# A macaron layer on one core: expert results weighed before they are turned, turned by DMA, with ScalarE normalising and fp16 products at the end

## The edit

- A pair's result is multiplied by its weights in VectorE straight from PSUM, still with channels in partitions. The weights of a routing are written to DRAM and read back for each pair, the same row into all 128 partitions (`weights_write`, `weights_read`).
- The two fp16 halves are then turned by a transposing DMA (`turn_y` on the sync engine), for all pairs but the last; that pair keeps the copy and the turn in TensorE (`turn_last`).
- The normalising of both kinds of layer norm, from the fifth chunk on for the expert layers, moves from VectorE to ScalarE (scale and bias; a small VectorE instruction makes the bias).
- In the last two phases (16 units) the second products are three fp16 ones, for which ScalarE and VectorE split the gelu's result into halves (`high`, `h_parts`).
- The orders of all engines' work are set anew.

```diff
-    WIDE = {0: (0, 1, 2, 3), ..., 5: (0, 1, 2, 3), 6: (0, 1, 2, 3), 7: (0, 1, 2, 3)}
+    WIDE = {0: (0, 1, 2, 3), ..., 5: (0, 1, 2, 3)}
...
+            def weights_write(r):
+                sp.wait_ge(top_found, r + 1)
+                sp.dma_start(weights_d[r], top[0:GB * E * len(ROUTED[r]), :]).then_inc(weights_out, 16)
+            def weights_read(k):
...
+                sp.wait_ge(weights_out, 16 * (r + 1))
+                if k >= W_RING:
+                    sp.wait_ge(y_weighed, k - W_RING + 1)
...
+                sp.dma_start(w_all[:, k % W_RING, :, :], src.broadcast_to([P, GB, 2 * CAP])).then_inc(weights_in[k % W_RING], 16)
+            def turn_y(yp):
+                wait_results(sp.wait_ge, yp)
+                if yp >= PAIRS:
+                    sp.wait_ge(scattered, (yp // PAIRS) * GB)
+                sp.dma_start_transpose(out=ys[:, yp % PAIRS, :, :, :].rearrange("p a b c -> p (a b) c"),
+                                       in_=yx[:, yp % 2, :, :, :].rearrange("p a b s -> p (a b s)")).then_inc(y_back[yp % 2], 16)
...
+            def normalise(tiles, r, shifts, z):
+                for t in range(CT):
+                    last = nc.scalar.activation(z[:, t, :], x[:, tiles.start + t, :], ACT.Identity, bias=shifts[:, t:t + 1],
+                                                scale=r[:, t:t + 1])
+                return last
...
             def y_weigh(yp):
-                p, i = divmod(yp, PAIRS)
-                dve.wait_ge(y_turned, yp + 1)
-                dve.wait_ge(topk_read, phases_placed(p))
+                if yp < LAST:
+                    dve.wait_ge(down_done, 2 * yp + 2)
+                    dve.wait_ge(weights_in[yp % W_RING], 16 * (yp // W_RING + 1))
+                else:
+                    dve.wait_ge(y_turned, 1)
...
+                if yp < LAST:
+                    nc.vector.scalar_tensor_tensor(yf[:, yp % 2, :, :].rearrange("p b s -> p (b s)"), y_ps(yp),
+                                                   wide_scale[:, :] if wide(2 * yp) else Y_SCALE,
+                                                   w_all[:, yp % W_RING, :, :].rearrange("p b s -> p (b s)"),
+                                                   ALU.mult, ALU.mult).then_inc(y_weighed, 1)
...
             def down(n, j):
...
-                    if e % 2 == 0:
-                        hold(y_copied, n // 2)
+                    if e % 2 == 0 and n >= 2:
+                        hold(y_weighed, n // 2)
...
-            def turn_y(yp):
-                hold(y_copied, yp + 1)
-                turn_bank_free()
+            def turn_last():
+                hold(y_copied, 1)
+                hold(gelu_done, UNITS - 1)
                 for b in range(GB):
-                    last = nc.tensor.transpose(turn_ps[:, b * P:(b + 1) * P], yt[:, yp % 2, b, :, :].rearrange("p a s -> p (a s)"), ident[:, :])
+                    last = nc.tensor.transpose(last_ps[:, b * P:(b + 1) * P], yt[:, b, :], ident[:, :])
...
             def scatter(sb_):
                 p = sb_ // GB
                 hold(onehot_ready, sb_ + 1)
-                wait_results(hold, PAIRS * p + PAIRS - 1)
+                wait_turned(hold, PAIRS * p + PAIRS - 1)
```

More of the change, by code:

```diff
@@ L184, in macaron_kernel @@
         xin = sb("xin", [P, RING, GB * 2, P], FP16)
[L185 to L188, removed]
+        w_all = sb("w_all", [P, W_RING, GB, 2 * CAP])
+        yt = sb("yt", [P, GB, 2 * CAP])
+        yf = sb("yf", [P, 2, GB, P])
+        yx = sb("yx", [P, 2, 2, GB, 2 * CAP], FP16)
+        ys = sb("ys", [P, PAIRS, 2, GB, C], FP16)
+        weights_d = [nc.dram_tensor(f"weights{r}", [len(phases) * GB * E, CAP], FP32, kind="Internal").ap()
+                     for r, phases in enumerate(ROUTED)]
         rows_d = [nc.dram_tensor(f"rows{p}", [GB * T, 2 * C], FP16, kind="Internal").ap() for p in range(NPH)]
@@ L219, in macaron_kernel @@
         ln_var, ln_rstd, normed, xn_ready = sem("ln_var"), sem("ln_rstd"), sem("normed"), sem("xn_ready")
+        shifted, shifted_a = sem("shifted"), sem("shifted_a")
         xn_high, xn_high_act, xn_ready_dve = sem("xn_high"), sem("xn_high_act"), sem("xn_ready_dve")
+        weights_out, weights_in = sem("weights_out"), [sem(f"weights_in{k}") for k in range(W_RING)]
         rows_out = [sem(f"rows_out{k}") for k in range(NPH)]
@@ L232, in macaron_kernel @@
         y_turned, y_weighed, y_high, y_split = sem("y_turned"), sem("y_weighed"), sem("y_high"), sem("y_split")
+        y_back = [sem(f"y_back{k}") for k in range(2)]
         y_split_dve, scattered, x_updated, out_sent = sem("y_split_dve"), sem("scattered"), sem("x_updated"), sem("out_sent")
@@ L259, in turned_uses, with halves_of, wait_turned @@
         def turned_uses(c):
-            return (c - 4) // 2 + 1
+            return (c - PRE) // 2 + 1
+        def halves_of(yp):
+            return yx[:, yp % 2, :, :, :] if yp < LAST else ys[:, yp % PAIRS, :, :, :]
+        def wait_turned(wait, yp):
+            for k in range(2):
+                if yp >= k:
+                    wait(y_back[k], 16 * ((yp - k) // 2 + 1))
         block = ctx.enter_context(nc.Block())
@@ L314, in _ @@
                 sp.dma_start(dst[:, :], src.rearrange("(c a) -> c a", a=1)).then_inc(att_in, 16)
-            for c in range(4):
+            for c in range(PRE):
                 rows_write(c)
+            weights_write(0)
+            weights_read(0)
+            weights_read(1)
+            weights_read(2)
+            weights_read(3)
             turn_in(0)
+            turn_in(1)
             xn_turn_dma(4)
+            weights_read(4)
             rows_write(4)
-            turn_in(1)
+            turn_in(2)
@@ L343, in _ @@
+            turn_in(11)
+            turn_y(8)
+            xn_turn_dma(9)
             rows_write(9)
-            xn_turn_dma(9)
+            turn_in(12)
+            weights_read(13)
+            turn_y(9)
+            turn_in(13)
+            weights_read(14)
             rows_write(10)
             xn_turn_dma(10)
+            turn_in(14)
+            turn_y(10)
+            weights_read(15)
+            rows_write(11)
             xn_turn_dma(11)
-            rows_write(11)
+            turn_in(15)
@@ L349, in _ @@
+            turn_y(11)
+            turn_y(12)
+            turn_y(13)
+            turn_y(14)
+            weights_write(2)
+            turn_y(15)
+            weights_read(16)
+            weights_read(17)
+            weights_read(18)
+            weights_read(19)
             turn_in(16)
             turn_in(17)
-            turn_in(18)
+            xn_turn_dma(12)
             rows_write(12)
-            xn_turn_dma(12)
+            weights_read(20)
             xn_turn_dma(13)
             rows_write(13)
+            turn_in(18)
@@ L365, in _ @@
+            turn_y(20)
             turn_in(24)
+            x_write(0)
+            weights_read(25)
             turn_in(25)
-            x_write(0)
+            turn_y(21)
+            weights_read(26)
             turn_in(26)
+            turn_y(22)
+            weights_read(27)
             turn_in(27)
+            weights_read(28)
+            turn_y(23)
+            weights_read(29)
             turn_in(28)
+            turn_y(24)
+            turn_y(25)
             x_write(1)
             turn_in(29)
+            weights_read(30)
@@ L422, in y_low @@
                 pool.wait_ge(y_high, yp + 1)
-                hi, lo = (ys[:, part, :, yp % PAIRS, :] for part in range(2))
+                hi, lo = (halves_of(yp)[:, part, :, :] for part in range(2))
                 nc.gpsimd.tensor_tensor(lo, yf[:, yp % 2, :, :], hi, ALU.subtract).then_inc(y_split, 1)
@@ L465, in _ @@
             fetch(7, 3)
+            rstd_of_att(0)
+            rstd_of_att(1)
             fetch(8, 0)
@@ L613, in xt_copy @@
                     act.wait_ge(scored, c - 1)
-                bank = SUMS if c in (1, 3) else TURN
+                bank = SUMS if c in (1, 3) else ATT
                 nc.scalar.copy(xt[:, c % 2, :, :, :],
@@ L713, in _ @@
             tables(ACT.Gelu)
+            w2_high_part(0)
+            w2_high_part(1)
+            w2_high_part(2)
+            w2_high_part(3)
+            gelu(0)
+            gelu(1)
+            ffn_norm(4)
             xn_high_cast(4)
-            gelu(0)
+            ffn_norm(5)
             xn_high_cast(5)
-            gelu(1)
-            y_copy(0)
-            xn_high_cast(6)
             gelu(2)
             y_high_copy(0)
+            gelu(3)
+            ffn_norm(6)
+            xn_high_cast(6)
@@ L794, in _ @@
+            ffn_norm(9)
             xn_high_cast(9)
             y_high_copy(8)
+            att_norm(2)
+            gelu(20)
+            zt_copy(2)
+            att_norm(3)
+            bt_make(2)
+            gelu(21)
+            zt_copy(3)
+            y_high_copy(9)
+            gelu(22)
+            bt_make(3)
+            ffn_norm(10)
+            xn_high_cast(10)
+            gelu(23)
+            y_high_copy(10)
             gelu(24)
```

(268 more changed lines are left out.)

705 lines of the change are left out of this document (336 added, 369 removed).

## The computation

```python
def ffn(x, gate_w, w1, w2):                      # 16 sequences, T = 256, C = 128, E = 8, cap = 64
    probs = softmax(x @ gate_w)
    top_p, top_idx = top_k(probs.T, cap)         # per sequence and expert
    xin = x[top_idx]
    y = (gelu(xin @ w1[e]) @ w2[e]) * top_p
    return zeros.at[top_idx].add(y)

def attn(x, W_in, b_in, log_A, B_vec, C, D):
    b = (x @ W_in + b_in) * B_vec
    h[t] = -exp(log_A) * h[t - 1] + b[t]
    return h @ C + x * D

x = x + 0.5 * ffn(layernorm(x))
x = x + attn(layernorm(x))
x = x + 0.5 * ffn(layernorm(x))
```

## Where the time went without the edit

| | before |
|---|---|
| median of 3 runs | 341.95 us (341.66 to 344.87) |
| the profiled execution | 342.11 us, span 340.3 us |
| busy: TensorE (PE) | 284.3 us, 84% |
| busy: VectorE (DVE) | 228.4 us, 67% |
| busy: ScalarE (ACT) | 159.6 us, 47% |
| busy: GpSimd (POOL) | 179.1 us, 53% |
| chain that ended last: PE's share | 72% |

### Profiler output for the unedited kernel

How to read it: one execution, slowest core, us unless ns; L and a number is a source line. 1 busy time by engine, 2 the same in 40 slices (tenths; PEclk the granted TensorE clock), 3 DMA queues, 4 the chain that set the end, 5 groups by cost and what they waited for, 6 DMA issues and landing times.

```text
span 340.3 us, 6493 instructions
## 1 busy us (share of the span) xinstructions
PE 284.3 (84%) x2338; PEld 242.2 (71%) x2338; DVE 228.4 (67%) x819; ACT 159.6 (47%) x201; POOL 179.1 (53%) x181
## 2 busy tenths in 40 slices
PE   0240019988999999999997798999999999999994
PEld 0240007767878879798886577888888888888884
DVE  5959897878767788779399888788498470111213
ACT  1588404546642551555644213454853263365051
POOL 4700288787217877841020078888634787781140
PEclk9999999999999999999999989999999999999999
DMA  6984026973403345445300022588520363741022
GB/s 209 340 217 122 10 69 143 190 154 87 94 7 80 85 99 75 101 97 128 79 2 2 0 71 71 65 200 192 119 34 25 86 147 77 148 101 40 0 64 62
DMA packets 70495, 33.13 MB, mean 97 GB/s; under 512 B 49600, under 2 KB 66368, under 8 KB 70464
## 3 DMA queue, kind: packets, MB, share of 16 engines
q1 hardware_dynamic: 66368, 24.33, 31.5%
q0 software_dynamic: 4096, 8.40, 10.3%
HBM read 14.88 MB, written 6.29 MB: 62 GB/s over the span
## 4 chain that ended last, share of the span: by engine, by line
PE 72%; issue 9%; SPq 7%; POOL 4%; DMA 4%; ACT 2%; DVE 1%; DVEq 0%; POOLq 0%; ACTq 0%
PE ps L1551 30%; PE ps L1531 22%; PE ps L1573 7%; PE ps L1563 4%; SPq L309 4%; POOL fetched L417 3%; PE ps L1621 3%; PE ps L1622 2%; PE ps L1611 2%; DMA fetched<-rows,places 1%; DMA xin<-fetched 1%; ACT yt L661 1%; DMA rows<-xn 1%; SPq L310 1%; PE ps L1603 1%
## 5 line engine op out<-in xcount | busy, mean ns | idle before, releaser
L417 POOL DMA_INDIRECT fetched<-rows,places x128 | 130.8, 1022 | 90.9 <-DVE places L1099 56.6
L1551 PE MATMUL ps<-hf,w2f 128*128 128x256 f32 x512 | 130.5, 383 | 2.5 <-ACT yt L661 1.4
L1531 PE MATMUL ps<-xin,w1s 128*128 128x256 f16 x768 | 103.8, 277 | 11.4 <-DMA xin<-fetched 11.4
L647 ACT ACTIVATE hf<-ps,gelu_scale 128x1024 f32<-128x1024 f32 x64 | 71.1, 1113 | 75.5 <-PE ps L1531 59.9
L1551 PEld LDWEIGHTS ps<-hf,w2f 128*128 128x128 f32 x512 | 88.7, 190 | 13.2 <-ACT hf L647 2.1
L1531 PEld LDWEIGHTS ps<-xin,w1s 128*128 128x128 f16 x768 | 75.1, 99 | 31.9 <-DMA xin<-fetched 12.0
L1139 DVE TENSOR_TENSOR yf<-ps,top_s 128x512 f32<-128x512 f32 x32 | 22.0, 688 | 37.1 <-PE ps L1563 35.0
L661 ACT ACTIVATE yt<-ps,wide_scale 128x512 f32<-128x512 f32 x32 | 21.9, 684 | 32.8 <-PE ps L1551 32.8
L1573 PEld LDWEIGHTS ps<-ys,onehot 128*128 128x128 f16 x512 | 30.9, 98 | 4.6 <-issue 1.8
L1573 PE MATMUL ps<-ys,onehot 128*128 128x128 f16 x512 | 33.4, 219 | 0.6 <-DVE x L1153 0.5
L1109 DVE TENSOR_SCALAR onehot<-iota,idx_s 128x256 f16<-128x256 f16 x128 | 30.2, 317 | 5.0 <-PE ps L1573 4.9
(11 more groups left out here) (107 smaller groups left out, 281.2 us busy)
## 6 DMA issues: line engine op xcount, KB each, us to landing
rows<-xn SPq DMA_DIRECT2D x16, 256.0 KB, 3.3
w1f<-in_L_ffn_w_dram SPq DMA_DIRECT2D x2, 1024.0 KB, 9.1
fetched<-rows,places POOLq DMA_INDIRECT x128
x<-in_L_attn_x_dram SPq DMA_DIRECT2D x3, 512.0 KB, 8.1
out_dram<-x SPq DMA_DIRECT2D x3, 512.0 KB, 3.2
x<-in_L_attn_x_dram SPq DMA_DIRECT2D x2, 256.0 KB, 3.2
xin<-fetched SPq DMA_TRANSPOSE x32
out_dram<-x SPq DMA_DIRECT2D x2, 256.0 KB, 2.5
```

The source lines that it names most:

```text
L417: nc.gpsimd.indirect_dma_start(out=fetched[:, k % RING, b, :], out_offset=None, in_=rows_d[p], in_offset=bass.IndirectOffsetOnAxis(ap=plac ...
L647: nc.scalar.activation(hf[:, n % BUFS, :], ps[:, lo:lo + 2, :].rearrange("p a s -> p (a s)"), ACT.Gelu, scale=gelu_scale[:, :]).then_inc(g ...
L1531: last = nc.tensor.matmul(ps[:, 2 * (n % 2) + j, m * SLOTS:(m + 1) * SLOTS], w1s[:, a, e, k4 * P:(k4 + 1) * P], xin[:, n // 2 % RING, :, e ...
L1551: last = nc.tensor.matmul(dst, w2f[:, e, k4, :], hf[:, n % BUFS, slots], start=(k4 == 0), stop=(k4 == HC - 1))
```

## Measured

The kernel now needs 5.7% more time.

| | before | changed |
|---|---|---|
| median | 342.38 us (341.66 to 344.87) | 361.98 us (360.82 to 366.52) |
| ratio, 95% interval | | 1.0574 (1.053 to 1.0617) |
| profiled execution's span | 340.3 us | 359.2 us |
| TensorE busy / not busy | 284.3 / 56.0 us | 273.3 / 85.9 us |
| mean granted TensorE clock | 0.995 | 0.976 |

Kernels with the added transfers vary by 3 to 9 us from run to run within one comparison, the kernel before by 1 to 3, so ratios, and differences in us that are worked out from ratios, leave out the slower executions at a lower granted clock, while medians keep them.

What follows compares the result with a forecast made beforehand. The prediction took TensorE to bound most of the kernel: 342 us, less 25 for turns moved off TensorE and fp16 second products, plus 4 for waits, gives 321 us, with 311 to 333 as the range.

Steps and rivals of the forecast that it cites:

- TensorE bounds the kernel, so its saved time counts: Most of the kernel: TensorE the limit, busy without a gap from 130 to 180 us; real holes in the first 80 us.
- The turns cost 18.9 us: Turns of results on TensorE: 19.5 us in all; 31 of 32 leave, saving 18.9 us.
- The fp16 products save 6.4 us: Second products of the last two phases: 0.40 us saved per unit on TensorE, 6.4 us for 16 units.
- About 4 us come back as waits: Added waits, chiefly in the first 80 us and around 180 to 230 us: about 4 us lost again.
- The other side that was named: Sync engine's strict order holds token turns: 3.5 us in each of eight phases, 28 us, giving 345 us; slower, chance 0.06.
- the gain of 25 us: Turns leaving TensorE plus fp16 second products: together about 25 us saved, most where TensorE is the limit.

## Review

### Why the prediction was wrong

**The main cause.** The change puts 62 more transfers of 256 KB, 31 result turns and 31 weight reads (the prediction counted 32), into the one ordered queue of the sync engine that also turns the tokens every pair needs. Replacing the result turns by plain copies took the kernel from 362 to 351 us, and leaving out 27 of the weight reads as well took it to 340, where it had been before the change. So these transfers are shown to cause the loss; how much of it comes through order, landing time and issue time stays open in part. Order is the part that shows most clearly. The sync engine waited over 89 us inside result turns and weight reads, a token turn went out 3.5 us after its last fetch in the median and no longer 1.6, and TensorE's waits for turned tokens and turned inputs of the scores rose from 12.9 to 35.3 us. Adding the same transfers to the kernel before, used by nobody, cost 12 us, most of it in one stretch where the sync engine stood 12.5 us at a result turn's wait with the next routing's input behind it. Slow landing shows in single cases: in the changed kernel a token turn took 7.24 us to land behind two result turns and an output write, against a median of 4.4. The costs do not add: with all the transfers left in, fp32 products at the end brought 10 us back, less work for GpSimd 8 and normalising on VectorE 6.

**"TensorE bounds the kernel, so its saved time counts".** True of the busy rows, wrong as a price. With three quarters of the turns taken out of the kernel before and nothing added, TensorE's busy time fell by 10.2 us and the time by 4.4 (2.4 to 6.5). A TensorE busy all through 130 to 180 us says that nothing else was late there, not how far the next limit is. What took the other half in that kernel was not singled out: its added idle time is 3.9 us in the profiled execution. In the changed kernel one near limit is shown: GpSimd issues 128 fetches, one each 1.25 us at best (0.95 us and 0.30 to the next), which is 160 us of its time beside its other work, and the chain of waits runs through these fetches from 204 to 278 us. Taking 15 small subtractions from GpSimd made that kernel 8 us faster, 5 of them after the edit acts.

**"The turns cost 18.9 us".** Mis-sized. A group's busy row takes in the time in which the group overlaps its neighbours on TensorE: the rows of all its groups in the kernel before add up to 344 us, where TensorE is busy for 284.3. The chain showed the price in the same trace: 0.44 us per turn, 13.6 us for 31. The kernel with fewer turns agrees: 10.2 us for 93 transpositions is 0.44 for four.

**"The fp16 products save 6.4 us".** Of TensorE's busy time, yes: alone in the kernel before they cut it by 6.0 us (284.3 to 278.3). Of the time, no: that kernel took 351.6 us, 3.2% more. The forecast counted the two splits as work for engines with room; they are steps on the way from gelu to product, 1.16 and 1.30 us for each unit, and TensorE stood idle for 8 of 28 us there. In the changed kernel fp32 products brought 10 us back; with copies for the turns and 27 reads fewer, fp16 and fp32 products took the same time within the spread (0.9911 and 0.9954 of the kernel before). So they hurt where the order leaves no slack; that late tokens take this slack in the changed kernel is argued, not shown.

**"About 4 us come back as waits".** The step that failed most. TensorE's time without work rose from 56.0 to 85.9 us, by 29.9. Some 13 of these go when the result turns become copies and 27 reads are left out (72.7 us idle); the other 17 stay, so the new orders and the longer way of a result cost about as much as the work they take from TensorE. Part of the 17 stands at the start: the first wait for turned tokens is 14.8 us against 11.1, still 14.5 with only the first four weight reads, which run just ahead of the first token turn, and 13.6 in the kernel before with the transfers added. TensorE's busy time, for its part, fell by only 11.0 us where turns and products promised 20 (13.6 and 6.4). The missing 9 are in good part the clock: the mean granted clock fell from 0.995 to 0.976, worth up to 7 us of the 359 by these means. In the trace, idle times of 2.9, 2.4, 2.6 and 4.3 us each had a stretch at 1.2 GHz behind them, half of the full 2.4; one of 3.1 us that ended at 248 us had none. The stretch between 322.2 and 329.0 us, at 0.54, follows right behind a wait for a token turn. The Trainium skill, "TensorE: Matmul & The Clock Gate", section "HAM oscillation — how this bites in real kernels", describes waits for DMA that cost clock afterwards. The trace agrees in part: three of the four waits were for a transfer, the one of 2.6 us was for ScalarE's normalising, and the one of 3.1 us, for a transfer too, cost no clock.

**The other side that was named.** The prediction gave a queue in strict order that holds token turns as its strongest way to 345 us, with a chance of 0.06 for slower. The runs bear that mechanism out. It was put at 3.5 us for each of eight phases, 28 us, with no row behind that figure; plain copies for the result turns and 27 reads fewer brought 22 us back, unevenly, from nothing to 5 us a phase in the profiled executions. The larger miss is the gain of 25 us set against it: so relieved, the kernel is about 3 us faster than the kernel before.

**What stays open.** With plain copies for the result turns and 27 reads fewer the changed kernel has 16 us less TensorE work than before and takes about the same time; its phase that carries the change of layers is shorter (53 us against 62 from its first `up` to the next phase's), most other phases longer. Which of the new orders does that was not tried. Normalising back on VectorE brought about 6 us, with runs from 353 to 363, and its way into the time was not traced.

### What to carry to other kernels

Before moving work off a busy engine, ask what the next limit is and how near: shorten the work in place, even if its results are then left unfinished, and see how much of the busy time arrives. Price a group by its steps on the chain, not by a busy sum of overlapping instructions. When a turn moves into a DMA, count the transfers already in that queue and what waits behind each wait of its issuer: a result turn that waits for its result also holds the next token turn.

### What the runs showed of the hardware

- Two split instructions of 1.16 and 1.30 us on other engines, in the way from gelu to product, left TensorE idle for 8 of 28 us, though its own work was cut by 0.4 us a unit.
- With the DMA engines at a share of 0.68, TensorE was busy for 90.11 of 91.90 us; the stretch in which one transfer waited 12.5 us ahead of others grew by 8.8 us.
- Idle times of TensorE of 2.4, 2.6, 2.9 and 4.3 us were each followed by a stretch at half clock, one of 3.1 us was not.
- The Trainium skill, "DMA: Bandwidth & Descriptors", section "Issuing engines are not separate DMA queues", says that transfers of all issuers share the same 16 DMA engines. No run here issues the result turns from another engine, so whether a second issuer would free the token turns is not shown.
